# The same instructions in a new order on four engines, with TensorE's early work in denser groups

## What was changed

Only the position tables change; the work, the buffers and the waits of each piece are the same. Nearly all positions of pieces on TensorE, VectorE, ScalarE and GpSimd move a little. The tables of the early part:

```diff
 POOL_WEIGHTS = (
-    24.667, 26.5,
+    24.5, 24.75,
 )
 ACT_WEIGHTS = (
-    3.333, 3.667, 8.5, 13.25, 13.75,
+    3.333, 3.667, 5.5, 12.333, 12.667,
 )
 ACT_PRE = (
-    2.333, 2.667, 7.5, 9.5, 12.5, 13.5, 17.5, 21.5, 24.667, 26.5, 28.75, 32.667, 36.333, 39.875, 42.6, 44.571,
+    2.333, 2.667, 7.5, 9.5, 11.333, 11.667, 18.5, 21.25, 25.5, 26.667, 29.167, 34.5, 36.5, 41.5, 45.083, 45.417,
...
 PE_WEIGHTS = (
-    2.2, 2.6, 2.8, 10, 10.5,
+    2.167, 2.5, 2.667, 9.4, 9.8,
 )
 PE_PRE = (
-    2.4, 4, 6, 9.5, 11.667, 12.333, 16, 18.333, 23.667, 24.333, 25.667, 30, 32.333, 34.2, 40, 40.4, 42.231, 46.714,
+    2.333, 2.833, 7.667, 8.333, 10.2, 10.6, 16, 18.333, 24.333, 24.667, 25.667, 30.333, 33.4, 34.6, 41.286, 41.381,
...
 PE_LIFE = (
-    (17.667, 20, 21.4, 21.8, 22.2, 22.6, 25.222, 25.444, 25.889, 26.111, 26.333, 26.556, 26.778, 29.333, 29.667,
-     30.333, 30.667, 31.667, 33.8, 35.333, 35.667, 36, 36.333, 38, 39.2, 39.4, 39.6, 39.8, 40.2, 40.6, 40.8,
+    (17.667, 20, 22, 23.333, 23.667, 24, 25.222, 25.444, 25.889, 26.111, 26.333, 26.556, 26.778, 29.333, 29.667,
+     30, 30.667, 32, 34.2, 35.4, 35.8, 36.6, 37.4, 38.2, 38.6, 39.667, 40.333, 41.095, 41.19, 41.571, 41.667,
...
 DVE_WEIGHTS = (
-    -0.5, 9.5, 11.2, 11.4, 13.5,
+    -0.5, 8.5, 11.167, 11.833, 12.5,
 )
 DVE_PRE = (
-    4.5, 7.5, 11.8, 12.5, 18.333, 21.25, 28.1, 28.4, 32.5, 39.167, 43.5, 46.2, 49.75, 52.5, 59.6, 60.75, 67.2,
+    2.5, 7.5, 11.5, 11.667, 18.333, 21.25, 28.2, 28.4, 33.333, 39.167, 43.5, 44.25, 49.889, 52.5, 59.375, 59.625,
```

More of the change, by code:

```diff
@@ L49 @@
 POOL_WEIGHTS = (
-    24.667, 26.5,
+    24.5, 24.75,
 )
 POOL_PRE = (
-    10.5, 27.333, 42.5, 56.5, 75.25, 91.5, 112.5,
+    11.5, 27.333, 42.333, 56.5, 75.25, 91.667, 122.25,
 )
 POOL_LIFE = (
[L56 to L63, removed]
+    (18.5, 24.25, 27.667, 31.5, 47.5,),
@@ L64 @@
+    (32.5, 41.5, 42.667, 55.333, 67.333,),
+    (51.5, 55.667, 62.5, 75.5, 91.333,),
+    (67.667, 75.75, 79.5, 94.5, 112.667,),
+    (87.5, 98.5, 99.5, 109.5, 122.5,),
+    (106.5, 110.5, 112.333, 125.333, 129,),
+    (122.75, 125.667, 128, 128.5, 129.25,),
+    (128.25, 128.75, 129.5, 129.75, 130,),
 )
 ACT_WEIGHTS = (
-    3.333, 3.667, 8.5, 13.25, 13.75,
+    3.333, 3.667, 5.5, 12.333, 12.667,
 )
 ACT_PRE = (
-    2.333, 2.667, 7.5, 9.5, 12.5, 13.5, 17.5, 21.5, 24.667, 26.5, 28.75, 32.667, 36.333, 39.875, 42.6, 44.571,
@@ L70 @@
-    49.5, 52.5, 55.667, 59.2, 60.833, 67.2, 69.25, 72.5, 75.6, 76.556, 81.667, 84.25, 89.143, 91.429, 93.167,
-    98.833, 100.857, 104.4, 108.333, 110.6,
+    2.333, 2.667, 7.5, 9.5, 11.333, 11.667, 18.5, 21.25, 25.5, 26.667, 29.167, 34.5, 36.5, 41.5, 45.083, 45.417,
+    49.5, 52.667, 57.2, 60.091, 60.636, 66.5, 68.2, 73.5, 76.111, 76.556, 82.571, 85.375, 88.25, 89.4, 93.167,
+    98.75, 100.857, 106.75, 108.8, 109.778,
 )
 ACT_LIFE = (
[25 rows of a table removed]
[24 rows of a table added]
 )
 PE_WEIGHTS = (
-    2.2, 2.6, 2.8, 10, 10.5,
+    2.167, 2.5, 2.667, 9.4, 9.8,
@@ L102 @@
 )
 PE_PRE = (
[3 rows of a table removed]
[3 rows of a table added]
 )
 PE_LIFE = (
[34 rows of a table removed]
[33 rows of a table added]
 )
 DVE_SUMS = (
-    11.6, 17.5, 28.3, 32.75, 43.167, 49.375, 60.5, 65.333, 76.5, 82.25, 91.2, 98.571, 106.833, 115.333, 123.444,
-    132.5,
+    11.333, 17.5, 28.1, 32.667, 43.667, 49.444, 59.875, 67.625, 75.5, 82.143, 91.5, 98.333, 106.333, 115.667,
+    123.727, 129.25,
 )
 DVE_WEIGHTS = (
-    -0.5, 9.5, 11.2, 11.4, 13.5,
+    -0.5, 8.5, 11.167, 11.833, 12.5,
 )
 DVE_PRE = (
-    4.5, 7.5, 11.8, 12.5, 18.333, 21.25, 28.1, 28.4, 32.5, 39.167, 43.5, 46.2, 49.75, 52.5, 59.6, 60.75, 67.2,
@@ L153 @@
-    68.75, 75.25, 76.333, 82.125, 86.625, 91.4, 94.333, 98.286, 101.25, 107.8, 109.833,
+    2.5, 7.5, 11.5, 11.667, 18.333, 21.25, 28.2, 28.4, 33.333, 39.167, 43.5, 44.25, 49.889, 52.5, 59.375, 59.625,
+    67.125, 68.857, 76.125, 76.625, 82.571, 86.5, 92.2, 92.6, 98.5, 100.5, 109.167, 110.25,
 )
 DVE_LIFE = (
[15 rows of a table removed]
[16 rows of a table added]
      142.75,),
[3 rows of a table removed]
[3 rows of a table added]
 )
```

## The program it belongs to

```python
# layer 0, mixer: a state-space scan over time, 16 states
x_in = x @ w_in;  dt_low, Bm, Cm = split(x_in @ w_x, [64, 80])
dt = softplus(dt_low @ w_dt + b_dt) * 0.099 + 0.001;  A = -exp(A_log)
def step(h, inp):
    dA = dtt[:, :, None] * A
    h = exp(dA) * h + einsum('bdn,bn,bd->bn', dA, bt, ut)[:, None, :]
    y = einsum('bdn,bn->bd', h, ct) + Dp * ut
x = layernorm(x + y)
# layer 0, feed-forward: base product, shared rank 16, top 2 of 6 routed rank-16 experts
x = layernorm(x + x @ base_W.T + base_b + shared + routed)
# layer 1, mixer: causal attention, 16 heads that share one q = k of 16 columns
att = softmax(where(causal, share @ share.T * 0.25, -inf))
x = layernorm(x + (att @ v) @ Wo + bo)
# layer 1, feed-forward, for two picked experts k
x = layernorm(x + sum_k top_v[k] * relu(x @ wi.T + (x @ A_k.T) @ B_k.T) @ wo.T)
```

## Baseline

| | before |
|---|---|
| median time | 859.21 us (857.61 to 859.36) |
| the profiled execution's time | 855.0 us |
| its span | 853.1 us |
| TensorE matmul busy | 750.4 us (88%) |
| TensorE weight load busy | 529.5 us (62%) |
| VectorE busy | 603.2 us (71%) |
| ScalarE busy | 457.0 us (54%) |
| GpSimd busy | 405.3 us (48%) |
| chain that ended last | TensorE 59%, VectorE 13%, ScalarE 8%, GpSimd 7%, issue 6%, DMA 5% |

### Profiler output for the unedited kernel

How to read it: one execution, slowest core, us unless ns; L and a number is a source line. 1 busy time by engine, 2 the same in 40 slices (tenths; PEclk the granted TensorE clock), 3 DMA queues, 4 the chain that set the end, 5 groups by cost and what they waited for, 6 DMA issues and landing times.

```text
span 853.1 us, 11054 instructions
## 1 busy us (share of the span) xinstructions
PE 750.4 (88%) x3862; PEld 529.5 (62%) x3862; DVE 603.2 (71%) x1074; ACT 457.0 (54%) x780; POOL 405.3 (48%) x326
## 2 busy tenths in 40 slices
PE   5767567779989899999999999999999997999685
PEld 2322143457747666676757777766786887878574
DVE  1668787899799969888976888999974533371122
ACT  1464545485637665749636576577564344423232
POOL 3375767685737285656556476458632020001000
PEclk9879688989999999999999999999999998999798
DMA  7855743644635454446333554535310000000000
GB/s 205 232 136 136 207 130 108 184 136 130 157 82 144 115 161 124 124 114 185 102 86 100 166 144 124 152 99 163 111 49 2 0 2 25 1 1 26 0 1 25
DMA packets 53339, 89.29 MB, mean 105 GB/s; under 512 B 6738, under 2 KB 14020, under 8 KB 53284
## 3 DMA queue, kind: packets, MB, share of 16 engines
q1 hardware_dynamic: 49060, 84.40, 35.6%
q10 hardware_dynamic: 4224, 4.19, 1.5%
HBM read 79.73 MB, written 8.85 MB: 104 GB/s over the span
## 4 chain that ended last, share of the span: by engine, by line
PE 59%; DVE 13%; ACT 8%; POOL 7%; issue 6%; DMA 5%; SPq 1%; ACTq 0%; POOLq 0%; DVEq 0%
PE gb L1180 11%; PE gb L1127 10%; POOL hst L589 5%; PE pb L931 4%; DVE hst L1395 4%; PE gb L900 4%; PE ys L985 4%; DMA bar<-dt_rows 4%; PE gb L902 3%; PE gb L901 3%; PE gb L1054 2%; PE gb L1040 2%; ACT rows_tm L734 2%; PE gb L1107 2%; PE gb L1082 2%
## 5 line engine op out<-in xcount | busy, mean ns | idle before, releaser
L589 POOL TENSOR_TENSOR hst<-hst,c_rep 128x1024 f32<-128x1024 f32 x128 | 302.5, 2366 | 33.2 <-DVE hst L1395 24.8
L1395 DVE TENSOR_TENSOR_SCAN hst<-bar,state,ib 128x512 f32<-128x512 f32 x192 | 232.2, 1262 | 12.9 <-ACT bar L725 10.6
L725 ACT ACTIVATE bar<-bar,a_nl 128x512 f32<-128x512 f32 x256 | 169.9, 715 | 35.1 <-DMA bar<-dt_rows 35.0
L1127 PE MATMUL gb<-vc,pring 128*128 128x257 f32 x544 | 130.0, 382 | 2.6 <-DVE rows_tm L1518 1.8
L1180 PE MATMUL gb<-w_out,mid 128*128 128x256 f32 x512 | 121.4, 382 | 0.0
L603 POOL TENSOR_TENSOR rstd<-veps,mhalf 128x4 f32<-128x4 f32 x24 | 24.3, 1012 | 183.7 <-DVE veps L1420 183.7
L1127 PEld LDWEIGHTS gb<-vc,pring 128*128 128x128 f32 x544 | 98.5, 190 | 15.9 <-issue 3.0
L1180 PEld LDWEIGHTS gb<-w_out,mid 128*128 128x128 f32 x512 | 93.7, 190 | 13.8 <-DVE mid L1527 1.7
L794 ACT ACTIVATE aring<-gb,absv 128x512 f32<-128x512 f32 x64 | 43.6, 684 | 87.5 <-PE gb L902 87.3
L1527 DVE SCALAR_TENSOR_TENSOR mid<-aring,sgn,gb 128x512 f32<-128x512 f32 x64 | 47.2, 740 | 57.0 <-ACT gb L799 42.1
L1395 DVE TENSOR_TENSOR_SCAN hst<-bar,ib 128x512 f32<-128x512 f32 x64 | 73.6, 1202 | 18.8 <-ACT bar L725 15.1
(11 more groups left out here) (201 smaller groups left out, 1164.9 us busy)
## 6 DMA issues: line engine op xcount, KB each, us to landing
bar<-dt_rows SPq DMA_DIRECT2D x256, 256.0 KB, 3.7
x_pre<-in_x SPq DMA_DIRECT2D x8, 512.0 KB, 4.8
dt_rows<-sp_a SPq DMA_DIRECT2D x16, 256.0 KB, 3.6
out_x<-rows_tm ACTq DMA_DIRECT2D x8, 512.0 KB, 2.9
b_sb<-bc_rows SPq DMA_DIRECT2D x7, 256.0 KB, 5.8
c_rep<-bc_rows SPq DMA_DIRECT2D x7, 256.0 KB, 6.2
vc<-in_w_i_t SPq DMA_DIRECT2D x1, 1024.0 KB, 5.2
w_out<-in_w_out_t SPq DMA_DIRECT2D x1, 1024.0 KB, 7.9
```

What stands on the lines that cost most here:

```text
L589: pool.tensor_tensor(h, h, c_rep[:, g % 2, 0:w].unsqueeze(1).to_broadcast([P, 2, w]), ALU.mult).then_inc(pr_ok, 1)
L725: nc.scalar.activation(h, h, ACT.Exp, scale=a_nl[:, w:w + 1]).then_inc(bar_ok, 1)
L1127: mm = nc.tensor.matmul(att(ql)[:, 0:D + 1], pring[:, k % 2, e * D + ql * P:e * D + (ql + 1) * P], vc[:, key_at(r, kt), :], start=(kt == 0 ...
L1395: V.tensor_tensor_scan(hst[:, k % RING, e, 0:cols(g)], bar[:, (g * TILES + o) % SLOTS, 0:cols(g)], ib[:, 0:cols(g)], 0.0 if starts(g) else ...
```

## Measured

The kernel needs nearly the same time, 0.42% less.

The kernel with the new order takes 854.87 us against 858.04 us (medians of 20 executions each); the ratio is 0.9958, with a 95% interval of 0.9938 to 0.9977. By the ratio, which the text uses throughout, that is 3.6 us of 858.04 us less, 2.0 to 5.3 us by the interval; the two medians differ by 3.2 us. The profiled execution took 852.53 us, with a span of 850.6 us.

The account below looks back on a forecast made before the run. The prediction took TensorE as the limit from 200 to about 700 us, gave the tail nothing and the front a net gain of 1 to 3 us, estimated at 2 us: 857.0 us, range 849 to 866 us.

Parts of the forecast that it names:

- the front decides: TensorE is the limit from 200 to about 700 us, so only the time before that can shorten.
- a lead there counts: A front gain, estimated at 2 us, counts in full, because TensorE's saturated part starts that much earlier.
- the middle and the tail give nothing: TensorE's saturated stretch can't be shortened by reordering the same work; the last chunk's TensorE positions hardly move: nothing given.
- the front's gain: Before TensorE's saturated part: a net gain of 1 to 3 us, with 2 us as the estimate.
- the clock in denser groups: Front projections and sums, 5.7 us of the chain from 30 to 112 us: at the high clock, some 2.8 us back.
- an earlier input of chunk 1: Second input projection and input product ahead of position 11's sum: chunk 1's input ready earlier, most of the delay regained.
- this group delays the products by 2 to 4 us: Work ahead of position 11's sum grows the 6.52 us gap on GpSimd's chain by perhaps 2 to 4 us.
- The feared case: State sums of positions 3 and 11 behind a wait; the five-buffer ring stalls scans by about 7 us, ending at 866 us.
- nothing is given back: Part of the feared case: the time lost by state sums of positions 3 and 11 is not regained.

## Review

### Why the prediction had the place right, came near in size by two misses that cancel, and was wrong about what brings the gain

**The main cause.** Half of chunk 1's decay input is finished earlier on VectorE, and TensorE no longer waits for it in front of its state sums. Chunk 1's decay input is made in two halves, each by a projection on TensorE, work on ScalarE and one piece of 0.67 us on VectorE; the next projection may start only when that piece has read the shared buffer. In the old order ScalarE's part of the first half was ready at 46.28 us, but VectorE did its piece at 51.39 us, after two more scan pairs. TensorE, which takes its work in a fixed order, waited 4.52 us for it ahead of the second projection, and 3.04 us for the second half ahead of the B and C projection. Both stood ahead of sums of states. The sums came late, the ring of five state pairs stayed full, the scans waited for sums twice, 1.41 and 2.15 us, and GpSimd's next six products took 18.30 us, where they took 15.39 us in the new order. Moving ten positions of that group alone, on TensorE, VectorE and ScalarE, took 852.2 us against 856.85 us, ratio 0.9955 (0.9935 to 0.9975), 3.9 us less. In the trace of those ten positions the first wait is 0.53 us, the second is gone and the scans wait for no sum there. The ten positions were not tried one by one: the same set also puts the B and C projection behind the sum of position 7, and how the gain divides between that and VectorE's piece is not shown.

**That the front decides, and that a lead there counts: right.** The prediction argued that TensorE is saturated from 200 us to about 700 us, so that time can only be won before. With the new positions below 32 alone the kernel took 851.18 us, ratio 0.9928 (0.9901 to 0.9956), 6.2 us less. In the profiled executions the ten positions have GpSimd's sixteenth product 5.9 us ahead of before (87.63 and 93.50 us) and its last one 5.5 us (641.08 and 646.61 us); the execution itself ended 2.5 us earlier (spans 850.5 and 853.1 us).

**That the middle and the tail give nothing: wrong, and the net is near by luck.** The prediction set the new order from chunk 2 on at zero. With the positions from 32 on alone the kernel took 859.97 us, ratio 1.0038 (1.0023 to 1.0053), 3.3 us more. TensorE was busy for 97.54 and 95.95 us of the stretches 300 to 400 and 500 to 600 us, where it was 98.86 and 97.57 us before. The engine that the forecast took as full was made to wait. This is the term that the sum lacked; the front's gain was mis-sized too, 1 to 3 us forecast and 6.2 us measured. The two misses cancel in part, and that the forecast of 2 us less stands near the measured 3.6 us is luck.

**That the gain comes from the clock in denser groups and from an earlier input of chunk 1: wrong in the main.** The prediction read the second decay projection for its 3.78 us at the low clock and gave no price to the 4.52 us of waiting in the same row. It then took what projections could win from their 4.6% of the chain from 30 to 112 us. But that share is the four matmuls at 94.11 us (3.75 of 82 us), which belong to chunk 2; the projection that waited isn't on that chain. What its wait cost stands there as idle time ahead of GpSimd's products, inside the 27.9% of "issue". The second input projection, the input product and the weight folds in their new places made no difference: 856.48 us against 856.85 us, ratio 1.0007 (0.9990 to 1.0023). The forecast that this group delays the products by 2 to 4 us and then gives most of it back has the right form and too large a size. Counted from the fourth product (49.72 us there, 49.59 us before), the fourteenth started 1.6 us later (88.75 and 87.02 us) and the sixteenth 0.3 us later (93.92 and 93.50 us).

**The clock.** It rose where the wait went: the second decay projection took 3.78 us before, after 4.52 us of idleness, and 1.98 us in the new order after 0.53 us, the two levels of 1.2 and 2.4 GHz. The Trainium skill ("TensorE: Matmul & The Clock Gate", Terms) says that a hardware block watches how busy the engine is and gates its clock by that. By that rule a closed gap gives clock back, and this projection agrees; the B and C projection, whose wait went too, took 2.78 us before and 2.86 us in the new order. And the clock is at most a by-product of the gain. The kernel with the new positions below 32 alone had a mean granted clock of 0.75 from 40 to 110 us, less than the 0.78 before, and was still 6.2 us faster. And with the new TensorE positions below 32 but the old ones on the other engines, the time was 857.7 us, ratio 1.0016 (1.0001 to 1.0032): TensorE waited 3.73 us for VectorE with its sums behind it, and the scans waited 9.5 us for sums. Denser groups on TensorE alone are not what wins.

**The feared case: the stall exists, but its condition was not met and its size was too large.** The prediction feared that a wait ahead of the sum of position 3 would stall the ring, at 866 us. In the full change the wait there is 0.53 us, since VectorE's piece moved too, into the end of an idle time of its own. The kernel with TensorE's new positions below 32 alone shows the feared stall, at 1.4 us by its ratio (0.1 to 2.7 us), not the 7 us that the prediction gave it. One scan waited 6.38 us for a sum, and GpSimd's sixth product started 5.7 us later than before (60.39 and 54.72 us). But the thirty-second started only 0.7 us later (165.53 and 164.87 us), so that "nothing is given back" did not hold.

What stays open: which pieces from chunk 2 on cost the 3.3 us, which of the ten positions count, and how the front's 6.2 us divides beyond their 3.9 us. All new positions below 17 together gave 5.1 us (ratio 0.9941, 0.9928 to 0.9955). Those of them outside the ten gave nothing by themselves, and the new positions from 17 to 32, most of them of chunk 0's life, gave a ratio of 0.9990 (0.9970 to 1.0010) by themselves. The parts may depend on each other, and the intervals are as wide as the difference.

### What to carry to other kernels

On engines that keep a fixed order, look for a piece that runs well after its input is ready, and that another engine waits for with the work behind it that frees a ring: here two pieces of 0.67 us on VectorE, the two halves of chunk 1's decay input, held TensorE for 4.52 and 3.04 us, the first of them 5.1 us after its input was ready. Move producer and consumer together: TensorE's new early positions without the other engines' gained nothing (ratio 1.0016), and with them 6.2 us. VectorE's piece alone was not tried. Test a re-ordering in stretches, as a gain in one (6.2 us) can hide a loss in another (3.3 us).

### What the runs showed beside this

SyncE's queue of DMA loads was another wait of this kind, and freeing it gave more than the whole change, 5.5 against 3.6 us. The load of the next x waits for GpSimd, and stood ahead of loads that ScalarE needs to make the decays for the scans, so nothing was issued from 73.4 to 81.7 us in the old order. With that load behind the last decay load of a chunk the old order took 852.44 us, ratio 0.9936 (0.9922 to 0.9949), and the order with the new front 846.45 us, ratio 0.9865 (0.9851 to 0.9880). That the two gains, 5.5 and 6.2 us alone, add up to 11.6 us together was not expected: I had thought that an earlier input of chunk 1 was what both bring.

Also, single executions of the re-ordered kernel spread from 848.06 to 859.7 us, with mean granted clocks of 0.959 and 0.950 in these two, and those of the kernel before from 854.41 to 860.12 us. Both are wider than the 3.6 us of the effect: one execution of each kernel would not have shown it.
